# Linear attention and a mixture of experts on one core: the order of stage 1, the boundary sums and the last low halves

**Profile.** One profiled execution on the slowest core, in us unless ns is written; L12 is line 12 of the kernel. 1 busy time (PEld: TensorE's weight loads), 2 busy tenths in 40 slices (PEclk: granted clock), 3 DMA queues, 4 the chain that ended last, 5 costly groups with the idle time before them and its releaser, 6 DMA issues.

```text
span 684.8 us, 15183 instructions
## 1 busy us (share of the span) xinstructions
PE 591.9 (86%) x4251; PEld 449.7 (66%) x4252; DVE 482.6 (70%) x1292; ACT 321.0 (47%) x569; POOL 184.2 (27%) x154
## 2 busy tenths in 40 slices
PE   6898978648788416899999999999999999998993
PEld 6665656438576404677777777777777777776771
DVE  6786875388999682576777767677776767776662
ACT  3777786524413132444544444454444445444541
POOL 1000000002777770032231323223132332313212
PEclk9999999755666556999999999999999999999997
DMA  8855614144765334132233322232332322223100
GB/s 303 352 211 224 261 49 149 59 150 134 277 225 196 135 142 151 34 49 50 46 56 56 48 48 43 49 47 54 56 47 48 47 47 37 37 38 48 24 3 1
DMA packets 30151, 68.97 MB, mean 101 GB/s; under 512 B 5409, under 2 KB 16545, under 8 KB 27937
## 3 DMA queue, kind: packets, MB, share of 16 engines
q1 hardware_dynamic: 16672, 51.18, 21.5%
q0 software_dynamic: 13440, 17.32, 14.2%
HBM read 41.40 MB, written 28.13 MB: 102 GB/s over the span
## 4 chain that ended last, share of the span: by engine, by line
PE 57%; DVE 3%; DMA 2%; POOL 2%; issue 2%; ACT 1%; DVEq 0%; SPq 0%; ACTq 0%; POOLq 0%
PE ps L1305 28%; PE ps L1321 17%; PE ps L1323 9%; PE ps L1335 2%; POOL rows_by_expert L460 1%; DMA out<-y,meta 1%; DMA rows_by_expert<-rows,idx 1%; PE ps L1260 1%; ACT zin L618 0%; DVE yv L1053 0%; DVE yu L1050 0%; DMA rin<-rows_by_expert 0%; ACT y L649 0%; PE ps L1143 0%; POOL out L478 0%
## 5 line engine op out<-in xcount | busy, mean ns | idle before, releaser
L1305 PE MATMUL ps<-zin,w_split 128*128 128x256 f16 (+1 forms) x1920 | 204.7, 265 | 4.2 <-ACT zin L618 4.1
L478 POOL DMA_INDIRECT out<-y,meta x72 | 111.8, 1553 | 310.8 <-ACT y L649 297.8
L1305 PEld LDWEIGHTS ps<-zin,w_split 128*128 x1920 | 176.4, 98 | 28.5 <-issue 6.1
L1321 PE MATMUL ps<-w_split,hhi 128*128 x576 | 173.5, 379 | 1.8 <-DVE yv L1053 1.3
L610 ACT ACTIVATE hhi<-hx 128x512 f16<-128x512 f32 (+1 forms) x160 | 93.3, 587 | 124.7 <-DVE hx L1065 124.1
L1065 DVE SCALAR_TENSOR_TENSOR hx<-ps,l_scale,b_scaled 128x512 f32<-128x512 f32 (+1 forms) x160 | 107.6, 692 | 17.1 <-issue 8.8
L460 POOL DMA_INDIRECT rows_by_expert<-rows,idx x64 | 70.1, 1095 | 183.2 <-DVE idx L965 164.3
L1323 PE MATMUL ps<-w_split,hlo 128*128 x576 | 115.2, 273 | 0.0
L1072 DVE SCALAR_TENSOR_TENSOR hlo<-hx,hhi 128x512 f16<-128x512 f32 (+1 forms) x160 | 101.3, 633 | 7.0 <-ACT hhi L610 1.0
L1323 PEld LDWEIGHTS ps<-w_split,hlo 128*128 128x128 f16 x576 | 56.3, 98 | 61.1
L649 ACT ACTIVATE y<-yv,meta 128x256 f32<-128x256 f32 x72 | 36.5, 508 | 97.6 <-DVE yv L1053 93.1
(11 more groups left out here) (178 smaller groups left out, 620.3 us busy)
## 6 DMA issues: line engine op xcount, KB each, us to landing
w_split<-w SPq DMA_DIRECT2D x14, 1024.0 KB, 7.8
rin<-rows_by_expert SPq DMA_DIRECT2D x32, 272.0 KB, 2.7
x_ring<-x SPq DMA_DIRECT2D x16, 512.0 KB, 4.0
q_transposed<-qt_ring SPq DMA_DIRECT2D x8, 512.0 KB, 2.8
qt_ring<-q_transposed SPq DMA_DIRECT2D x8, 512.0 KB, 5.9
out<-x SPq DMA_DIRECT2D x8, 512.0 KB, 7.3
w_stage<-w SPq DMA_DIRECT2D x2, 1024.0 KB, 6.9
out<-y,meta POOLq DMA_INDIRECT x72, 3.8
```

The source lines that it names most:

```text
L478: g.indirect_dma_start(out=out, out_offset=bass.IndirectOffsetOnAxis(ap=meta[:, u, h, E:E + 1], axis=0), in_=y[:, u % 2, h], in_offset=Non ...
L1305: ins = t.matmul(ps[:, k, h * TS:h * TS + W], w, zin[:, u % 2, zz, 0:W], start=(n == 0), stop=(n == 3 * CC - 1))
L1321: t.matmul(ps[:, 4 + h], hhi[:, u % 2, c, h * P:(h + 1) * P], both, start=(c == 0), stop=False)
```

**Old kernel.**

| | before |
|---|---|
| median of 3 executions | 687.65 us (686.19 to 688.08) |
| the profiled execution's own time | 686.52 us |
| its span | 684.8 us |
| PE busy | 591.9 us (86%), mean granted clock 0.908 |
| DVE busy | 482.6 us (70%) |
| ACT busy | 321.0 us (47%) |
| POOL busy | 184.2 us (27%) |

**Reference program.**

```python
def _L0_attn_ref(x, Wq, bq, Wk, bk, Wv, bv):      # x: (1, 4096, 256), layer-normalised
    q, k, v = x @ Wq + bq, x @ Wk + bk, x @ Wv + bv        # 8 heads of 32
    Q, K = elu(q) + 1.0, elu(k) + 1.0
    KV = einsum('nshd,nshv->nhdv', K, v / L)
    Z = 1.0 / (einsum('nlhd,nhd->nlh', Q, K.sum(axis=1)) + EPS)
    return (einsum('nlhd,nhdv,nlh->nlhv', Q, KV, Z) * L).reshape(B, L, C)

def _L0_ffn_ref(x, gate_w, w1, b1, w2, b2):       # layer-normalised again
    scores, idx = top_k(softmax(x @ gate_w.T), 2)          # scores divided by their sum
    h = relu(einsum('td,ehd->teh', x, w1) + b1)            # hidden 1024
    return einsum('ted,te->td', einsum('teh,edh->ted', h, w2) + b2, combine)

x = x + _L0_attn_ref(_layernorm(x), ...)
x = x + _L0_ffn_ref(_layernorm(x), ...)
```

**Patch.** In a slot of stage 1 TensorE now does the four K projections, both Q chunks and the transposes of the next group first and the four phi(K) products last. ScalarE does the first square of the next batch after two exponentials, and all roundings after the fourth one. VectorE normalises four tiles in a row and ends the older Q chunk later. At the boundary the squares, their sums and the scales stand ahead of the KV matrix. The three last low halves wait until POOL has issued all scatters (`all_sent`).

```diff
         params_in = sem("params_in")
+        all_sent = sem("all_sent")
         x_in = [sem("x_in0"), sem("x_in1")]
...
             written_out(NG, [(scatter, 1)])
+            pool.sem_inc(all_sent, 1)
...
-            def kq_side(i, u):
-                b = 2 * i + u
-                k_tile(i, u, 0)
-                k_tile(i, u, 1)
-                q_chunk(i, u, 0)
-                k_tile(i, u, 2)
-                round_piece(BATCHES[b][0])
-                k_tile(i, u, 3)
-            def rest(i, u):
-                b = 2 * i + u
-                if b == NG - 1:
-                    act.wait_ge(kv_sum, GT * NG)
-                    a.activation(m_in[:, 0], ps[:, MBANK[0], 0:C + 1], ACT.Copy).then_inc(m_sb, 1)
-                    act.wait_ge(mt_psum, 1)
-                    a.activation(m_turned[:], ps[:, KBANK[0]].rearrange("p (c n) -> p c n", n=C), ACT.Copy).then_inc(mt_sb, 1)
-                for n in BATCHES[b][1:]:
-                    if b < NG - 1:
+            def slot(g):
+                b = g - 1
+                i, u = b // 2, b % 2
+                ahead = BATCHES[g]
+                if b >= 0:
+                    k_tile(i, u, 0)
+                    k_tile(i, u, 1)
+                w_square(ahead[0])
+                if b >= 0:
+                    q_chunk(i, u, 0)
+                    k_tile(i, u, 2)
+                    k_tile(i, u, 3)
+                if b >= 0:
+                    for n in BATCHES[b] if g < NG else BATCHES[b][:1]:
                         round_piece(n)
-                q_chunk(i, u, 1)
-            def squares(b):
-                for n in BATCHES[b]:
+                if g < NG:
+                    zt_copy(g // 2, g % 2)
+                for n in ahead[1:]:
                     w_square(n)
+                if b >= 0:
+                    q_chunk(i, u, 1)
...
             act.wait_ge(params_in, 16 * NPARAM)
-            written_out(NG, [(kq_side, 1), (zt_copy, 0), (rest, 1), (lambda i, u: squares(2 * i + u), 0)])
+            for g in range(NG + 1):
+                slot(g)
+            act.wait_ge(kv_sum, GT * NG)
+            a.activation(m_in[:, 0], ps[:, MBANK[0], 0:C + 1], ACT.Copy).then_inc(m_sb, 1)
+            act.wait_ge(mt_psum, 1)
+            a.activation(m_turned[:], ps[:, KBANK[0]].rearrange("p (c n) -> p c n", n=C), ACT.Copy).then_inc(mt_sb, 1)
             act.wait_ge(kv_all, 2)
...
                 round_piece(n)
-            squares(NG)
             for n in BATCHES[NG]:
...
                         statistics(xr[:, u], j, stats1)
-                if g >= 2:
-                    q_fin(g - 2, u, 1)
                 if norm:
...
                     root(r, k, 1.0)
-                    if kv_on:
-                        w_scale(w, b, k - 3)
-                if kv_on:
-                    w_scale(w, b, 4)
+                    if k >= 5 and kv_on:
+                        w_scale(w, b, k - 5)
                 for k in range(7, RSTEPS):
                     root(r, k, 1.0)
+                    if k <= 9 and kv_on:
+                        w_scale(w, b, k - 5)
                 if norm:
...
                         dve.wait_ge(zt_psum, g - 1)
-                    normalise(z[:, u], xr[:, u], 0, z1)
-                    normalise(z[:, u], xr[:, u], 1, z1)
+                    for j in range(GT):
+                        normalise(z[:, u], xr[:, u], j, z1)
                 k_fin(2)
-                if norm:
-                    normalise(z[:, u], xr[:, u], 2, z1)
-                    normalise(z[:, u], xr[:, u], 3, z1)
                 k_fin(3)
-                if kv_on and norm:
-                    low_half(BATCHES[b][0])
+                if g >= 2:
+                    q_fin(g - 2, u, 1)
+                if kv_on:
                     q_fin(b, ub, 0)
-                    for n in BATCHES[b][1:]:
+                    for n in BATCHES[b] if norm else BATCHES[b][:1]:
                         low_half(n)
...
             v.tensor_copy(m_in[:, 1], ps[:, MBANK[1], 0:C + 1]).then_inc(m_sb, 1)
-            low_half(BATCHES[NG - 1][0])
+            q_fin(NG - 1, (NG - 1) % 2, 1)
+            w, _ = chain(wscale_s, 4 * NG)
+            for k in range(3):
+                w_scale(w, NG, k)
             dve.wait_ge(mt_psum, 1)
             v.tensor_copy(ksum, ps[0:1, KBANK[1], 0:C]).then_inc(mt_sb, 1)
-            q_fin(NG - 1, (NG - 1) % 2, 0)
-            w, _ = chain(wscale_s, 4 * NG)
+            for k in range(3, 5):
+                w_scale(w, NG, k)
             dve.wait_ge(kv_all, 1)
...
             v.tensor_copy(b1bound[:], b1sum).then_inc(b1_read, 1)
-            q_fin(NG - 1, (NG - 1) % 2, 1)
             for n in BATCHES[NG - 1][1:]:
                 low_half(n)
-            for k in range(5):
-                w_scale(w, NG, k)
             for n in BATCHES[NG]:
...
+            dve.wait_ge(all_sent, 1)
             for n in BATCHES[NG + 1]:
...
                     batch_sum(g)
-                    add_kv(0)
                     proj(2)
-                    add_kv(1)
                     proj(3)
-                    add_kv(2)
+                    q_chunk(1)
                 else:
-                    add_kv(3)
-                    if g == NG - 1:
-                        turn_sums()
-                    q_chunk(1)
+                    for j in range(GT):
+                        add_kv(j)
...
+            pe.wait_ge(h_steps, 1)
+            t.matmul(b1sum, ones32[:], b1max[:], start=True, stop=True).then_inc(b1_all, 1)
+            batch_sum(NG)
+            turn_sums()
...
                 ins.then_inc(kv_all, 1)
-            pe.wait_ge(h_steps, 1)
-            batch_sum(NG)
-            t.matmul(b1sum, ones32[:], b1max[:], start=True, stop=True).then_inc(b1_all, 1)
             pe.wait_ge(b1_read, 1)
```

**Outcome.** New time over old: 0.9672, so faster.

The changed kernel takes 665.46 us (median, 664.64 to 666.22), against 687.87 us for the kernel before beside it: ratio 0.9672, 95% interval 0.9655 to 0.9689. The profiled execution's span is 663.0 us, 21.8 us shorter. The table splits the two spans at operations that both timelines show.

A forecast was written before the change was run, and what follows sets the result against it. The prediction took TensorE, with holes, as the limit in stage 1. It summed 12 us there, 6.7 at the end of stage 1 and 2 at stage 3's start to 20.7 of 687.65 us: 667 us, 660 to 677.

The forecast's parts named there:

- TensorE is the limit of stage 1, with holes that the new order closes, 12 us.: Stage 1 slots: TensorE idles 1.69 and 0.43 us in 14.45; about 1.5 of 2.1 us gained in each of eight.
- The place of the phi(K) products in TensorE's order and the place of the squares in ScalarE's both act.: Stage 1 slots: phi(K) products last cover the exponentials, one square moves; both within the 12 us, not sized apart.
- One square and the roundings move to places where nobody waits for them.: Stage 1, each slot: one square and the roundings move where nobody waits for them yet; within the 12 us.
- The boundary between stages 1 and 2 gets 6.7 us shorter.: End of stage 1, from VectorE's copy of the sums: 20.0 us become about 13.3, 6.7 us less.
- the chain from the copy of the KV sums to the end of ScalarE's block-diagonal copy: Boundary after stage 1: 6.6 us, left after the copy with a 2 us rounding and two low halves of 2.35 us.
- With the low halves behind the scatters, the scatters end 3 us sooner and stage 3's split starts 2 us sooner.: Start of stage 3: scatters end about 3 us sooner, three low halves follow, VectorE's split starts some 2 us sooner.
- The way to a slower kernel, a wait of TensorE for the square in each slot,: Stage 1: square ahead of last two exponentials costs TensorE 2.1 us in each of eight slots; about 696 us; slower 0.04.

**Why the forecast of the time was right, and one of its steps wrong.**

The forecast was 667 us (660 to 677); measured were 665.46 us. The main cause was named: stage 1's slots on TensorE. With the stage-1 orders of TensorE and ScalarE both put back the kernel takes 683.9 us, 18.4 us more than with them, where the whole change gained 22.4 us, and a slot takes 14.60 us instead of 11.82. That the total came within 2 us is partly luck. The profiled executions differ by 21.8 us, where the forecast's sum was 20.7: the slots of stage 1 gave 6.1 us and the boundary 1.2 us more than forecast, a late start of stage 1 took 3.75 us that were not forecast, the start of stage 3 gave 1.7 us less, and stage 3 was 0.9 us longer.

- *TensorE is the limit of stage 1, with holes that the new order closes, 12 us.* The mechanism is right, the size too small: 14.4 us up to the copy of the KV sums, 18.1 in the eight slots less 3.75 at the start. The forecast took the idle times printed for one slot (1.69 + 0.43 us) for its whole loss and 12.33 us for its work, and counted on only 1.5 us of the loss. The work is 11.82 us, the spacing of slots without any wait. The printed idle is short, since the ends of matmuls are modelled: in the changed kernel the next operation starts 1.72 us behind the start of a Q chunk, whose row prints 1.88 us. By starts, the hole ahead of the phi(K) product was about 2.5 us: the sum of squares came 1.84 us late (115.86 us, behind a Q chunk that began at 112.30), and the product 0.82 us behind it instead of 0.14. About 1.6 us of the gain are not holes but TensorE's clock, granted 0.51 from 59.9 to 63.4 us before and 1.00 through all seven slots after.
- *The place of the phi(K) products in TensorE's order and the place of the squares in ScalarE's both act.* True, but they overlap. TensorE's order put back alone costs 6.1 us (671.56), ScalarE's alone 0.8 us (666.24), both 18.4 us. Either order alone gives the exponentials and the squares most of the time that they need: slots of 12.31 us with TensorE's new order and 12.68 with ScalarE's. VectorE's order put back alone leaves slots of 12.07 us.
- *One square and the roundings move to places where nobody waits for them.* True in seven slots; in the first the square stood in front of a copy and ScalarE stood idle 8.32 us until the weight's DMA was there, so the copy behind it came 3.05 us later than before. The first sum came 3.75 us later than before. With ScalarE's old order it came 1.96 us sooner than that, and the rest goes with TensorE's clock: from 11 to 20 us the granted clock was 0.81 with and without that wait, 1.00 before, and two rows of four projections took 1.68 and 1.91 us instead of 1.03. Why the clock was lower there is not shown.
- *The boundary between stages 1 and 2 gets 6.7 us shorter.* Measured 7.9 us. Putting the square, sum and scale of one weight piece back behind the KV matrix costs 7.6 us (673.02), and 6.2 us between the profiled executions, all of them at the boundary. The term that was too long is the chain from the copy of the KV sums to the end of ScalarE's block-diagonal copy: taken as 6.6 us from the kernel before, it took 5.4 us (110.13 to 115.54), now that the last Q chunk and one low half stand ahead of it.
- *With the low halves behind the scatters, the scatters end 3 us sooner and stage 3's split starts 2 us sooner.* This step failed, twice. The low halves did not go behind the scatters: the semaphore rose while three of eight scatters were still to start, and the stretch from the first low half to stage 3's first product got 0.3 us shorter (16.61 us, 16.93 before). And when a small POOL write behind the last scatter raised it, the scatters did end 3.2 us sooner, but the split started 1.1 us later (14.7 us behind the tables, 13.6 in the changed kernel), 666.41 us in all: the three low halves, and 3.15 us behind them in which VectorE waited for nothing that the profile shows, had become the chain.
- *The way to a slower kernel, a wait of TensorE for the square in each slot,* did not come: no row of the seven slots shows one.

Not forecast: stage 3, which the change does not touch, was 0.9 us longer in the profiled execution. No run tells why; over the eight traces of these kernels, all with the same stage 3, it took 419.2 to 420.3 us.

**What to carry to other kernels.**

In an engine that runs in order, put the work that needs another engine's fresh result last in the slot, and work that needs only old results in front of it; size the gain by the spacing of starts in a stretch without waits, not by the idle times that the profile prints. When two orders are changed together, undo each alone and both: here 6.1 and 0.8 us, but 18.4 together, so neither run alone would have shown what the change was worth. A semaphore that is to say "done" must be raised by an instruction that ends after the work, and even then a wait only pays if what it delays is not the next chain.

**What was not expected of the hardware.**

- A bare semaphore increment on POOL's queue behind eight indirect DMAs released its waiter with three of them still to start; one raised by a 0.09 us memory write behind them came right after the last (231.13, low half at 231.25).
- An indirect DMA issue on POOL takes 0.97 us alone and 1.96 to 2.21 us beside a low half (two SBUF inputs on VectorE). The Trainium skill's "GPSIMD Engine Reference" (Specifications) says that POOL's SBUF interfaces are shared with VectorE and names contention with VectorE instructions that have two SBUF inputs; with the low halves held back the three went to 0.97 us, so the trace agrees.
- TensorE's granted clock fell to its lower level (1.2 GHz) in stage 1's slots only where TensorE had just idled 1.69 and 0.43 us: once in the seven slots of the kernel before (0.51 from 59.9 to 63.4 us), twice with the old orders of TensorE and ScalarE both put back (0.56 and 0.54), and in none of the six other traces, whose longest printed hole there is 1.00 us. It did not fall behind every such pair.
